# Re-planning VectorE's side work in a fused attention and FFN kernel, with fewer early projection tiles and a longer final lag in the FFN

**Profile.** The page is one execution under the profiler, slowest core; times in us unless marked ns, Lnnn a source line. Parts: engine busy times, 40 slices in busy tenths (PEclk is TensorE's granted clock), DMA queues, the critical chain, the costliest instruction groups (busy, mean ns, idle before and its releaser), DMA issues.

```text
span 1193.2 us, 28418 instructions; the slowest of 8 cores (1188.3 to 1193.2 us)
## 1 busy us (share of the span) xinstructions
PE 1082.7 (91%) x8974; PEld 594.7 (50%) x9138; DVE 884.4 (74%) x1487; ACT 815.8 (68%) x1110; POOL 254.6 (21%) x311
## 2 busy tenths in 40 slices
PE   2579999999989999999988999989999999999698
PEld 1355556555555665555555444434444444444243
DVE  4447788888787887887872788877777777777665
ACT  2578889888878999999998444566666666555100
POOL 5330000000000000000022134133323333434374
PEclk9799999999999999999999999989999999999999
DMA  8535647464542766756583444454454444443252
GB/s 238 161 44 144 203 128 211 145 194 160 160 140 65 183 166 177 175 160 194 165 203 119 160 177 177 166 179 115 149 152 139 145 149 144 150 151 116 71 176 89
DMA packets 84062, 183.07 MB, mean 153 GB/s; under 512 B 24816, under 2 KB 28944, under 8 KB 83920
## 3 DMA queue, kind: packets, MB, share of 16 engines
q1 hardware_dynamic: 79248, 172.52, 46.3%
q0 software_dynamic: 4240, 8.69, 4.6%
q10 hardware_dynamic: 432, 0.04, 0.0%
HBM read 164.44 MB, written 25.17 MB: 159 GB/s over the span
## 4 chain that ended last, share of the span: by engine, by line
PE 69%; ACT 14%; issue 7%; DVE 6%; POOL 2%; DMA 1%; ACTq 0%; DVEq 0%; POOLq 0%
PE psC L882 17%; PE psA L900 16%; ACT probs L387 13%; PE psS L482 11%; PE psV L499 6%; PE psA L868 5%; PE psQ L431 4%; PE psQ L447 3%; PE psQ L440 3%; PE psC L900 2%; DVE hq L1074 1%; PE psX L892 1%; PE psX L900 1%; DMA xhead<-x 1%; PE psQ L459 0%
## 5 line engine op out<-in xcount | busy, mean ns | idle before, releaser
L387 ACT ACTIVATE probs<-psS 128x1024 bf16<-128x1024 f32 x512 | 506.8, 1022 | 71.6 <-PE psS L482 54.5
L482 PE MATMUL psS<-qz,kroll 128*128 128x512 bf16 x918 | 282.0, 379 | 25.5 <-ACT probs L387 15.0
L882 PE MATMUL psC<-xqT,w1q_sb 128*128 128x512 bf16 x986 | 239.0, 381 | 2.0
L900 PE MATMUL psA<-w2q_sb,hq 128*128 128x512 fp8e4 x896 | 216.0, 382 | 16.6 <-DVE hq L1074 16.6
L499 PEld LDWEIGHTS psV<-v_sb,probs 128*128 128x128 bf16 x4096 | 183.7, 98 | 75.5 <-issue 3.1
L793 POOL TENSOR_TENSOR h_act<-h_act,shb_sb 128x512 f32<-128x512 f32 x128 | 164.5, 1288 | 250.8 <-DVE hq L1074 197.5
L499 PE MATMUL psV<-v_sb,probs 128*128 128x65 bf16 x4096 | 199.6, 194 | 1.0 <-ACT probs L387 0.6
L882 PEld LDWEIGHTS psC<-xqT,w1q_sb 128*128 128x128 fp8e4 x1024 | 99.3, 98 | 116.5 <-issue 1.8
L900 PEld LDWEIGHTS psA<-w2q_sb,hq 128*128 128x128 bf16 x896 | 87.5, 98 | 126.4 <-issue 24.9
L1023 DVE SCALAR_TENSOR_TENSOR u_sb<-psC,cws,u_sb 128x511 f32<-128x511 f32 x128 | 95.8, 749 | 70.3 <-ACT u_sb L818 70.1
L818 ACT ACTIVATE u_sb<-psC,cws 128x510 f32<-128x510 f32 (+2 forms) x128 | 87.5, 683 | 58.5 <-PE psX L892 56.9
(11 more groups left out here) (109 smaller groups left out, 1065.7 us busy)
## 6 DMA issues: line engine op xcount, KB each, us to landing
strm<-w_t SPq DMA_DIRECT2D x128, 512.0 KB, 4.6
w2q_sb<-w2q_stage SPq DMA_DIRECT2D x112, 256.0 KB, 2.7
w1q_sb<-w1q_stage SPq DMA_DIRECT2D x64, 256.0 KB, 2.8
xhead<-x SPq DMA_DIRECT2D x16, 512.0 KB, 7.2
strm<-x SPq DMA_DIRECT2D x16, 512.0 KB, 5.1
xarea<-x SPq DMA_DIRECT2D x16, 512.0 KB, 4.6
res_stage<-xarea SPq DMA_DIRECT2D x16, 512.0 KB, 3.0
xarea<-res_stage SPq DMA_DIRECT2D x16, 512.0 KB, 5.5
```

Source lines behind the costliest of these rows:

```text
L387: s.activation(out=probs[:, (i % NP) * 1024:(i % NP + 1) * 1024], in_=psS[:, b * 1024:(b + 1) * 1024], func=AF.Exp, scale=0.125, bias=-B0) ...
L482: mm = t.matmul(psS[:, b * 1024 + hh * 512:b * 1024 + (hh + 1) * 512], kTv[:, hp % 2, kc * 128:(kc + 1) * 128], qz[:, (it % 4) * 1024 + hh ...
L882: mm = t.matmul(mbank(g), w1q_sb[:, o + cc * 256:o + cc * 256 + 128], xqTv[:, cc, tb * 512:tb * 512 + 512], start=(cc == 0), stop=(cc == N ...
L900: return t.matmul(gbank(k, j), hq[:, o:o + 128], w2q_sb[:, w:w + 512], start=(jc == 0), stop=(jc == NJC - 1))
```

**Timings so far.**

- median of 3 runs: 1193.39 us (1192.78 to 1327.0)
- the profiled execution: 1194.74 us, span 1193.2 us (cores 1188.3 to 1193.2)
- TensorE (PE) busy: 1082.7 us, 91%
- VectorE (DVE) busy: 884.4 us, 74%
- ScalarE (ACT) busy: 815.8 us, 68%
- GpSimd (POOL) busy: 254.6 us, 21%
- chain that ended last: PE 69%, ACT 14%, issue 7%, DVE 6%, POOL 2%, DMA 1%
- 512 exps: 506.8 us, 1022 ns each; 71.6 us idle before them, 54.5 us of it for the scores

**Reference program.**

```python
xn = layernorm(x)                        # x: (8, 2048, 1024), eps 1e-5
# attention, 16 heads of 64
q, k, v = (xn @ wq.T + bq), (xn @ wk.T + bk), (xn @ wv.T + bv)
scores = where(xn[:, :, 0] != 0, q @ k.T * 64 ** -0.5, -inf)   # mask by key
attn = softmax(scores) @ v               # per head
a = attn @ wo.T + bo
# BitNet FFN, hidden size 4096
xq = round(xn * 127 / rowmax(|xn|)) / (127 / rowmax(|xn|))
wq = lambda w: clip(round(w / mean(|w|)), -1, 1) * mean(|w|)
h = silu(depthwise_conv1d(xq @ wq(w1).T, conv_w, conv_b))      # 3 taps over the sequence
hq = round(h * 127 / rowmax(|h|)) / (127 / rowmax(|h|))
out = x + a + hq @ wq(w2).T
```

**Patch.** It touches three places.

- Head: statistics of tile i now come ahead of the moving out of jobs of iteration i-5 (before: i-3), and the reciprocal roots are found for tiles in groups of 2, 2, 4, 4, 4 (before: eight groups of 2). The loads of the first key and query weights are issued after the second group (before: the first), those of the constants after the third.
- The plan of VectorE's side stream: parts are placed where a table of microseconds leaves room beside the moving out of jobs, 1.1 us per step, up to 40 steps before the end of attention. Before, weights spread them evenly over all steps but the first two of each 16, up to 24 before the end. Four "w" chunks go with each "x" tile (before: five), "m" comes ahead of the last "x" tile, and the transposes of "x" and the matmul of "m" are due four steps later (before: two). The jobs are placed twice, first without "x" and "m".
- FFN: 12 projection tiles go with mm1 of block 0, 2.5 groups each (before: 16, two each), and 4 with the first four groups of block 1. mm2 skips four of its places in the last block, so that 10 units are left at its end (before: 6), and the last row maximum, the chain and the first two units of block 3 are moved to suit. `finals` follows the unit that completes it.

```diff
-        strm_items += [("w", ch) for ch in range(5 * n, min(5 * n + 5, NW))]
-        if 5 * n < NW <= 5 * n + 5:
-            strm_items.append(("m", 0))
-        strm_items.append(("x", n))
+        strm_items += [("w", ch) for ch in range(4 * n, 4 * n + 4)] + [("x", n)]
+    strm_items.insert(strm_items.index(("x", NT - 1)), ("m", 0))
     strm_items += [("gap", 0)] + [("z", ch) for ch in range(NW)]
-    weight = {"w": 2.5, "x": 4.6, "m": 1.0, "gap": 8.0, "z": 3.7}
-    parts = {"w": 1, "x": 4, "m": 1, "gap": 0, "z": 3}
-    total_w = sum(weight[k] for k, _ in strm_items)
-    free_steps = [i for i in range(HS + 2, NSTEP - 24) if i % NT not in (0, 1)]
-    step_strm = {i: [] for i in range(NSTEP)}
...
-                ready_x[n] = i
...
-    step_pieces = {i: [] for i in range(NSTEP)}
+    part_us = {"w": [1.2], "x": [0.9, 1.2, 0.9, 1.8], "m": [0.3], "gap": [5.0],
+               "z": [0.8, 0.8, 0.9]}
+    evac_us = {"k": 0.75, "q": 1.55, "v": 0.6, "t": 0.75, "x": 0.65, "m": 1.0}
+    norm_us = 1.5
+
...
+    def place_jobs():
+        pieces = {i: [] for i in range(NSTEP)}
+        wait_list = sorted(due, key=lambda jb: due[jb])
+        ends, kinds = [-9, -9], ["v", "v"]
+        cur, nxt, credit = None, 0, 0
+        for step in range(HS, NSTEP):
...
+        assert cur is None and not wait_list, (cur, wait_list)
+        return pieces
...
+    step_pieces = place_jobs()
+    room = []
+    for i in range(NSTEP):
+        used = sum(evac_us[j[0]] for j, p in step_pieces[i] if p == last_piece[j[0]])
+        used += norm_us if i % NT == 1 and i >= NT else 0
+        room.append(1.1 - used)
+    room_at, acc = [], 0.0
+    for i in range(NSTEP):
+        acc = max(0.0, acc + room[i]) if HS + 2 <= i < NSTEP - 40 else acc
+        room_at.append(max(acc, room_at[-1] if i else 0.0))
+    total_us = sum(sum(part_us[k]) for k, _ in strm_items)
+    step_strm = {i: [] for i in range(NSTEP)}
+    ready_x, ready_m = {}, 0
+    acc = 0.0
+    for kind, n in strm_items:
+        for part, us in enumerate(part_us[kind]):
+            pos = acc / total_us * room_at[-1]
+            i = next(i for i in range(NSTEP) if room_at[i] > pos)
...
     for n, step in ready_x.items():
-        due[("x", n, 0)] = due[("x", n, 1)] = step + 2
...
+        due[("x", n, 0)] = due[("x", n, 1)] = step + 4
+    due[("m", 0, 0)] = ready_m + 4
+    step_pieces = place_jobs()
...
+    LNG = [(0, 2), (2, 4), (4, 8), (8, 12), (12, 16)]
...
-            cols = slice(2 * p, 2 * p + 2)
-            ve, y, a, b = (ln_w[:, 2 * k:2 * k + 2] for k in range(4))
-            g.wait_ge(sem("ln_v"), 2 * (p + 1))
+            i0, i1 = LNG[p]
+            cols = slice(i0, i1)
+            ve, y, a, b = (ln_w[:, 4 * k:4 * k + i1 - i0] for k in range(4))
+            g.wait_ge(sem("ln_v"), i1)
...
-        for p in range(NT // 2):
+        for p in range(len(LNG)):
             rsqrt(p)
-            if p == 0:
+            if p == 1:
                 g.dma_start(out=wqk[:, 1024:2048], in_=wk_d[0]).then_inc(sem("wk_l0"), 16)
                 g.dma_start(out=wqk[:, 0:1024], in_=wq_d[0]).then_inc(sem("wq_l0"), 16)
-            if p == 1:
+            if p == 2:
                 for dst, src in [(bvc[:], bv_d[:]), (cws[:], cw_d[:]), (cbc[:], cb_d[:]),
                                  (cwe[:], cwe_d[:]), (identf[:], idf_d[:]),
                                  (ones128[:], ones128_d[:])]:
@@ -360,8 +377,9 @@
...
-            if i % 2 == 0:
-                s.wait_ge(sem("ln_s"), i // 2 + 1)
+            for p, (i0, i1) in enumerate(LNG):
+                if i == i0:
+                    s.wait_ge(sem("ln_s"), p + 1)
...
-        for i in range(NT + 4):
+        for i in range(NT + 6):
             if i < NT:
                 stats(i)
-            if i == 4:
+            if i == 5:
                 v.wait_ge(sem("cstq"), 16 * 2)
-            if 3 <= i:
-                for job in head_after[i - 3]:
+            if 5 <= i:
+                for job in head_after[i - 5]:
                     evac(job)
...
     LAG = 6
+    LAG_END = 10
...
+    R_END = NPAIR - LAG_END
...
+    step_at, nr = {}, 0
+    for g in range(NJC + LAG, NTB * NJC):
+        if g // NJC < NTB - 1 or g % NJC not in (23, 25, 27, 29):
+            step_at[g] = nr
+            nr += 1
+    assert nr == R_END
+    step_at[NTB * NJC] = R_END
...
+    NPT = 12
+    m1_after = [range(2 + (5 * ti + 1) // 2, 2 + (5 * ti + 6) // 2) for ti in range(NPT)]
...
-        for ti in range(NT):
+        for ti in range(NPT):
             proj(ti)
-            for jc in (2 * ti + 2, 2 * ti + 3):
-                if jc < NJC:
-                    mm1(0, jc)
+            for jc in m1_after[ti]:
+                mm1(0, jc)
         for tb in range(1, NTB):
             for jc in range(NJC):
+                if tb == 1 and NPT + jc < NT:
+                    proj(NPT + jc)
                 mm1(tb, jc)
-                r = (tb - 1) * NJC + jc - LAG
+                r = step_at.get(tb * NJC + jc)
                 if r == 0:
                     t.wait_ge(sem("pj_ev"), 2 * NT)
-                if r >= 0:
+                if r is not None:
                     mm2_pair(r)
                 if jc == 3:
...
-        for r in range(NPAIR - LAG, NPAIR):
+        for r in range(R_END, NPAIR):
             mm2_pair(r)
-            if r == NPAIR - 3:
+            if r == R_END + 4:
                 chain_max(NTB - 1)
-            if r == NPAIR - 1:
+            if r == R_END + 6:
                 chain_rows(NTB - 1)
...
-        for jc in range(NJC - 4):
+        for jc in range(2):
             r = NPAIR + jc
             t.wait_ge(sem("f_q"), r + 1)
             w2_wait(r)
             for j in range(4):
+                mm2_one(k7, r, j, jc, 256 + (j // 2) * 128)
+        for jc in range(2):
+            r = NPAIR + jc
+            for j in range(4):
                 if jc == 0:
                     t.wait_ge(sem("f_fin"), 4 * (k6 - 1) + j + 1)
+                mm = mm2_one(k6, r, j, jc, (j // 2) * 128)
+            mm.then_inc(sem("f_m2"), 1)
+        for jc in range(2, NJC - 4):
+            r = NPAIR + jc
...
-        for ti in range(NT):
-            for jc in (2 * ti, 2 * ti + 1):
+        for ti in range(NPT + 1):
+            for jc in (m1_after[ti - 1] if ti >= 1 else range(2)):
                 conv(0, jc)
                 if jc >= 5 and jc % 2 == 1:
                     amax(0, (jc - 5) // 2)
-            evac(ti)
+            if ti < NPT:
+                evac(ti)
         for tb in range(1, NTB):
             for jc in range(NJC):
-                if jc == 21:
-                    finals(2 * tb - 2)
-                if jc == 5 and tb >= 2:
-                    finals(2 * tb - 3)
-                r = (tb - 1) * NJC + jc - LAG + 1
-                if r >= 0:
+                r = step_at.get(tb * NJC + jc)
+                if r is not None and r % 16 == 15:
+                    finals(r // 16)
+                r = step_at.get(tb * NJC + jc + 1)
+                if r is not None:
                     rnd(r)
+                if tb == 1 and NPT + jc < NT:
+                    evac(NPT + jc)
                 conv(tb, jc)
                 if jc == 0:
                     amax(tb - 1, 14)
@@ -1116,17 +1162,19 @@
                     chain(tb - 1)
...
-        for r in range(NPAIR - LAG + 1, NPAIR):
+        for r in range(R_END + 1, NPAIR):
             rnd(r)
-            if r == NPAIR - LAG + 1:
+            if r == R_END + 1:
                 amax(NTB - 1, 14)
-            if r == NPAIR - LAG + 2:
+            if r == R_END + 4:
                 amax(NTB - 1, 15)
                 amax_fold(NTB - 1)
-            if r == NPAIR - 3:
+            if r == R_END + 6:
                 chain(NTB - 1)
+        rnd(NPAIR)
+        rnd(NPAIR + 1)
         finals(2 * NTB - 3)
-        for jc in range(NJC):
...
             w1_load(n)
+        n = NB1
         for ti in range(NT):
             res_store(ti)
-            w1_load(ti + NB1)
+            units = m1_after[ti].start if ti < NPT else NJC
+            while 2 * (n - NB1) + 2 <= units:
+                w1_load(n)
+                n += 1
```

More of the change, by code:

```diff
@@ L90, in _build @@
     mvv = mvar.ap().rearrange("p (t k) -> p t k", k=2)
-    ln_w = E(nc.sbuf_tensor("ln_w", [128, 4 * 2], F32))
+    ln_w = E(nc.sbuf_tensor("ln_w", [128, 4 * 4], F32))
     shc = E(nc.sbuf_tensor("shc", [128, 16], F32))
@@ L160, in _build @@
     for n in range(NT):
-        strm_items += [("w", ch) for ch in range(5 * n, min(5 * n + 5, NW))]
-        if 5 * n < NW <= 5 * n + 5:
-            strm_items.append(("m", 0))
-        strm_items.append(("x", n))
+        strm_items += [("w", ch) for ch in range(4 * n, 4 * n + 4)] + [("x", n)]
+    strm_items.insert(strm_items.index(("x", NT - 1)), ("m", 0))
     strm_items += [("gap", 0)] + [("z", ch) for ch in range(NW)]
-    weight = {"w": 2.5, "x": 4.6, "m": 1.0, "gap": 8.0, "z": 3.7}
-    parts = {"w": 1, "x": 4, "m": 1, "gap": 0, "z": 3}
```

(80 more changed lines are left out.)

**Forecast.** TensorE, busy for 91% of the span, was taken to bound the kernel, so only its idle time could be won: 9 + 4 + 6 + 7 = 26 us, giving 1168 us, 8 times in 10 between 1157 and 1182 us.

**Outcome.** Run time went down by 0.97%.

The changed kernel takes 1181.9 us (median), the kernel before took 1193.09 us in the same comparison: ratio 0.9903, 95% interval 0.9888 to 0.9917, faster by 1.0%. Some executions ran in a slower state, with a lower clock on the cores of one die; the ratios compare fast executions alone, and without the slow ones the medians given here would be lower by up to 1.0 us. The profiled execution took 1182.18 us, with a span of 1180.6 us on core 1.

The account below looks back on a forecast made before the run.

Parts of the forecast that it names:

- the four terms of the sum: Gains forecast by place: head 9, attention 4, FFN between blocks 0 and 1 6, FFN end 7 us; together 26 us.
- Head, forecast 9 us: Head: longer statistics lead and one root for four tiles widen the circle, so TensorE sets the pace; 9 us gained.
- The forecast's idle time: Head: TensorE's idle time to win back, 6.6 us between 60 and 90 us and about 2.5 us before 60 us.
- Attention, forecast 4 us: Attention: later due steps and placing by room save about 4 us; the 15.0 us waits for exps are not shortened.
- Projection, forecast 6 us gained: FFN, 690 to 870 us: four projection tiles fill TensorE's idle 5.8 and 2.7 us as block 1 begins; 6 us gained.
- End of the FFN, forecast 7 us: FFN, 1110 to 1140 us: ten units instead of six cover about 7 of 9.35 us idle behind the last chain.
- The way to a slower kernel that I named: Side stream ending 16 steps earlier crowds VectorE, holding TensorE at most jobs; roots in fours delay first keys; about 1205 us.

**Why the prediction had the direction right and the gain too large.**

I forecast 1168 us, 25 us off 1193.4; measured were 1181.9 us and 1.0% (0.9903, 0.9888 to 0.9917). That this lies just inside my range of 1157 to 1182 us is luck: two of the four terms of the sum did not come. The main cause of the measured gain is the new end of the FFN. With ten instead of six units of the second matmul (mm2) left beside the last chain, the part from the first mm2 to the end fell from 403.5 to 392.3 us on the median core. With that end alone put back the kernel was level with the one before (0.9999, 0.9988 to 1.001). The main cause of the shortfall is the head, which gained 0.2 of 9 us because its two changes cancel.

- *Head, forecast 9 us, measured 0.2.* This is the step that failed most. In the head the engines wait for each other in a circle: GpSimd's root for a group of tiles, the normalising and transposing of a tile, its value job on TensorE, VectorE's moving out of that job, and the statistics that VectorE has behind it and that the next root needs. I wrote that with statistics two iterations further ahead and one root for four tiles this circle "spans more tiles". I had counted the two as gains that add, but they cancel. The root of a group waits for the statistics of its last tile. Two iterations more of lead let these statistics run two tiles further ahead of the jobs, but a group of four ends two tiles later than a group of two that begins with the same tile. The group that begins with tile 8 needs the statistics of tile 9 before and of tile 11 after; either way VectorE takes them behind the moving out of tile 4's value job. So the circle spans four tiles in 18.2 us, before and after. Two runs show it. Going back to roots for two tiles while keeping the lead of five gave 1169.6 us, and keeping roots for four while leading by seven gave 1171.3 us. In both the circle spans at least six tiles, and on the slowest core the run of exps begins at 77.7 and 79.2 instead of 91.2 us. The forecast's idle time was there to be won, and more of it than I had counted; the change as written does not reach it.
- *Attention, forecast 4 us, measured 3.5.* The size was right, and the sign of the mechanism too: on the median core TensorE's waits for VectorE between 70 and 655 us fell from 14.8 to 9.8 us, while its waits for exps, which I had taken as fixed, rose from 11.8 to 14.0 us. That the two add up to so nearly the forecast is partly luck, and which piece of the new plan brings the gain was not tried.
- *Projection, forecast 6 us gained, measured 2.2 us lost.* I took TensorE's idle time at the seam between blocks 0 and 1 for a lack of matmuls, which four projection tiles would fill. But TensorE was waiting there for VectorE (4.3 us for the row maximum and 1.6 us for the first rounded unit, on the slowest core). With the four tiles in that place VectorE has to empty them too before it gets to the chain, and 3.2 us of waits for the chain's rows are left (on the slowest core). So the seam gave 2.7 us, not 6. What it gave was lost inside block 0, where 3.6 to 6.1 us of waits for edge products appeared (before: 0.9 us on the slowest core, none on the others). Leaving GpSimd's bias addition out brought these to 2.0 us and the part from 139.0 to 136.2 us. So these additions, which hold up VectorE's one-column additions when the two meet, account for the loss, and even without them the part gains only 0.6 us on the kernel before.
- *End of the FFN, forecast 7 us, measured 11.2.* The mechanism was right. I priced only the cover of four units, and left out the clock. The waits from 1080 us on fell by 7.9 us (11.4 to 3.5), and the granted clock between 1110 and 1140 us rose from 0.89 to 1.00, worth an estimated 3.3 us (0.11 of 30 us).

The way to a slower kernel that I named, VectorE crowded by the shorter room for its stream, did not come: attention became 3.5 us shorter, and the run of exps at the end of the head began at 90.5 us, where before it began at 90.7.

**What to carry to other kernels.**

When engines wait for each other in a circle, write down which item of one round the next round's first wait needs, and count the items in between. A longer lead and a larger batch act on that count in opposite directions, and here they cancelled to within 0.2 us. Before filling an idle stretch with other matmuls, look at who ends the wait there: an engine that has to serve the filling too gives back only a part of it, here 2.7 of the 6 us expected. And look at what the new order does elsewhere: here it cost more, in waits behind collisions of VectorE with GpSimd, than the filling gained. More independent matmuls left beside the last serial chain gained the most, and gained twice, since the waits that they covered had also lowered the clock.

**What the runs showed of the hardware.**

A VectorE addition of one column with both inputs in SBUF, the on-chip memory, took 0.16 us, or up to 2.31 us when it began during a 2.35 us GpSimd addition, and then ended within 0.02 us of it. The Trainium skill says this in "SBUF — State Buffer", section "Who interferes with whom": a VectorE instruction with two SBUF inputs contends with a GpSimd instruction that reads SBUF, and whoever comes second is blocked entirely. The trace agrees where VectorE comes second.

Waits of 3 to 4 us on TensorE went with a lower clock. Around the two longest waits of the old end, 3.25 and 4.07 us, the mean granted clock over 30 us was 0.89 on seven cores of the kernel before, with part of that stretch at the lower level, 1.2 GHz; in the changed kernel, where no wait there was above 1.2 us, it was 1.00. The same waits do not always cost the same: on core 3 of the kernel before it was 0.94. The 16 matmuls behind the wait of 3.25 us show the difference, first on core 6 and then on core 3:

```profile
1120.92 5.30 PE L900 MATMUL psA<-w2q_sb,hq 128*128 128x512 fp8e4 x16 [3.25 <-DVE hq L1074]
```

```profile
1118.54 3.61 PE L900 MATMUL psA<-w2q_sb,hq 128*128 128x512 fp8e4 x16 [3.25 <-DVE hq L1074]
```

In the head the clock was 0.77 between 30 and 60 us, where TensorE worked 19.15 us, and 0.89 where it was kept busier, 24.54 us.
